# The causal mask of the diagonal tiles: a minimum on VectorE in place of mask products on TensorE

### What does this kernel compute?

```python
xn = layernorm(x)                                  # x: 2 x 2048 x 512, f32
Xn = layernorm(xn) * ln_g + ln_b
Q, K, V = Xn @ Wq + bq, Xn @ Wk + bk, Xn @ Wv + bv # 16 heads of 32
scores = einsum('bhqd,bhkd->bhqk', Q, K) / sqrt(32)
scores = where(causal, scores, -inf)
A = softmax(scores)
s = einsum('bhqk,bhkd->bhqd', A, V) @ Wo + bo
h = square(relu(xn @ ternary(w_fc).T))             # 512 to 1280
g = silu(h @ ternary(w_proj).T)
out = x + s * g
```

### Which lines change?

The identity and the mask in bf16 go, and so does the mask product. A constant f32 tile `keep_kq` (128 x 128) holds 1e30 where the key is not later than the query and 0 elsewhere. After the exponential of a diagonal tile, VectorE writes the minimum of the weights and this tile over the 128 x 128 block on the diagonal, for four heads in one instruction (128 x 512 elements). There is one such instruction for each diagonal key tile, 128 in all, issued in VectorE's order a step ahead of the products with the values. Those products, and the sums where they include a diagonal tile, wait for it.

```diff
+def masks_by(n):
+    return sum(len(ITEMS[m][2]) for m in range(n + 1) if ITEMS[m][2][0][0] >= JT * ITEMS[m][1])
...
                         for key, q0, at in parts:
                             to = st_ps[:, (HQ * n + h) % 3, at:at + G - q0]
-                            diagonal = key >= JT * g
                             last = nc.tensor.matmul(to, kb[0:98, u % 2, h, key * P:(key + 1) * P], qc[0:98, k % Q_RING, h, q0:G],
-                                                    start=True, stop=not diagonal)
-                            if diagonal:
-                                last = nc.tensor.matmul(to[:, 0:P], kept["identb"][:], kept["mask_kq"][:], start=False, stop=True)
+                                                    start=True, stop=True)
...
-                    pe.wait_ge(s_exp, HQ * n + HQ)
+                    if parts[0][0] >= JT * g:
+                        pe.wait_ge(s_masked, masks_by(n))
+                    else:
+                        pe.wait_ge(s_exp, HQ * n + HQ)
...
                 def add(n):
                     k, g, parts, _ = ITEMS[n]
                     pool.wait_ge(s_exp, HQ * n + HQ)
+                    if parts[0][0] >= JT * g:
+                        pool.wait_ge(s_masked, masks_by(n))
...
+                def mask(n):
+                    dve.wait_ge(s_exp, HQ * n + HQ)
+                    keep = kept["keep_kq"][:].rearrange("p (a n) -> p a n", a=1).to_broadcast([P, HQ, P])
+                    for key, q0, at in ITEMS[n][2]:
+                        w = w32[:, n % W_RING, :, at:at + P]
+                        nc.vector.tensor_tensor(w, w, keep, ALU.min).then_inc(s_masked, 1)
...
+                        if part == 0 and n + 1 < N and ITEMS[n + 1][2][0][0] >= JT * ITEMS[n + 1][1] and n >= -1:
+                            mask(n + 1)
```

More of the change, by code:

```diff
@@ L342, in _ @@
                 nc.gpsimd.memset(ones[:], 1.0).then_inc(s_zero, 1)
-                for t in (kept["ident16"], kept["identb"], kept["mask_kq"], kept["mask_qk"], minus16):
+                for t in (kept["ident16"], kept["mask_qk"], minus16):
                     nc.gpsimd.memset(t[:], 0.0).then_inc(s_zero, 1)
+                nc.gpsimd.memset(kept["keep_kq"][:], BIG).then_inc(s_zero, 1)
                 nc.gpsimd.memset(kept["half"][:], -0.5).then_inc(s_zero, 1)
-                pool.wait_ge(s_zero, 8)
-                for t in (kept["ident32"], kept["ident16"], kept["identb"]):
+                pool.wait_ge(s_zero, 7)
+                for t in (kept["ident32"], kept["ident16"]):
                     nc.gpsimd.affine_select(out=t[:], in_=t[:], compare_op=ALU.not_equal, fill=1.0, base=0,
@@ L351, in _ @@
                                         pattern=[[-1, P]], channel_multiplier=1).then_inc(s_ones, 1)
-                nc.gpsimd.affine_select(out=kept["mask_kq"][:], in_=kept["mask_kq"][:], compare_op=ALU.is_ge, fill=-BIG,
+                nc.gpsimd.affine_select(out=kept["keep_kq"][:], in_=kept["keep_kq"][:], compare_op=ALU.is_ge, fill=0.0,
                                         base=0, pattern=[[1, P]], channel_multiplier=-1).then_inc(s_ones, 1)
@@ L753, in item @@
                     last.then_inc(s_pj, 1)
-                pe.wait_ge(s_ones, 6)
+                pe.wait_ge(s_ones, 5)
                 pe.wait_ge(ld_vec, 80)
@@ L974, in attend_block @@
         s_av, s_oc = sem("s_av"), sem("s_oc")
-        s_add = sem("s_add")
+        s_add, s_masked = sem("s_add"), sem("s_masked")
         s_turn, s_taken = sem("s_turn"), sem("s_taken")
@@ L1468, in add @@
                     dve.wait_ge(s_exp, HQ * n + HQ)
+                    if parts[0][0] >= JT * g:
+                        dve.wait_ge(s_masked, masks_by(n))
                     if parts[0][0] == 1:
@@ L1526, in build @@
         kept = dict(
-            ident32=sb("ident32", [P, P], F32), ident16=sb("ident16", [P, P], F16), identb=sb("identb", [P, P], BF16),
-            mask_kq=sb("mask_kq", [P, P], BF16), mask_qk=sb("mask_qk", [P, G], BF16),
+            ident32=sb("ident32", [P, P], F32), ident16=sb("ident16", [P, P], F16),
+            keep_kq=sb("keep_kq", [P, P], F32), mask_qk=sb("mask_qk", [P, G], BF16),
             half=sb("half", [P, JT], F32),
```

### What did one profiled run look like?

The page is one execution under the profiler, slowest core; times in us unless marked ns, Lnnn a source line. Parts: engine busy times, 40 slices in busy tenths (PEclk is TensorE's granted clock), DMA queues, the critical chain, the costliest instruction groups (busy, mean ns, idle before and its releaser), DMA issues.

```text
span 1649.5 us, 28806 instructions
## 1 busy us (share of the span) xinstructions
PE 1592.3 (97%) x10801; PEld 737.0 (45%) x10801; DVE 1160.2 (70%) x2493; ACT 938.4 (57%) x1941; POOL 1056.0 (64%) x551
## 2 busy tenths in 40 slices
PE   6899998989999999999999999999999999998998
PEld 4555554534344444444444444444444444443433
DVE  6574545559877877877687778777776777675657
ACT  4355333326575666668576766665665657565640
POOL 2123335106894999499679949895989599985200
PEclk9899999989999999999999999999999999999999
DMA  5455453351013101310321032114213322211225
GB/s 200 150 154 189 137 186 105 122 160 40 33 30 103 36 30 39 78 43 24 88 58 36 14 103 94 62 48 133 68 55 94 87 81 68 77 40 65 84 83 179
DMA packets 118307, 143.44 MB, mean 87 GB/s; under 512 B 8580, under 2 KB 84376, under 8 KB 118168
## 3 DMA queue, kind: packets, MB, share of 16 engines
q1 hardware_dynamic: 118168, 141.60, 27.7%
HBM read 83.63 MB, written 57.67 MB: 86 GB/s over the span
## 4 chain that ended last, share of the span: by engine, by line
PE 60%; POOL 13%; DVE 3%; issue 2%; ACT 0%; DMA 0%; SPq 0%; POOLq 0%; DVEq 0%; ACTq 0%
PE o_ps L1176 13%; PE mx_ps L108 12%; PE st_ps L1140 12%; POOL acc L1370 11%; PE ff_ps L1241 7%; PE ff_ps L1225 6%; PE mx_ps L1194 4%; PE mx_ps L1210 4%; PE st_ps L1143 2%; PE mx_ps L1190 1%; DVE mx L118 1%; DVE den L1444 1%; POOL o L1381 1%; POOL s_tl L1376 0%; DVE acc L1475 0%
## 5 line engine op out<-in xcount | busy, mean ns | idle before, releaser
L1302 ACT ACTIVATE w<-st_ps 128x512 f32<-128x512 f32 (+1 forms) x1152 | 596.1, 571 | 383.4 <-PE st_ps L1140 212.1
L1370 POOL TENSOR_TENSOR acc<-acc,w 128x2048 f32<-128x2048 f32 x142 | 643.2, 4530 | 5.7
L118 DVE TENSOR_REDUCE mx<-mx_ps 128x1 f32<-128x512 f32 x752 | 502.8, 685 | 132.3 <-PE mx_ps L108 124.4
L108 PE MATMUL mx_ps<-kb,qc 96*128 96x512 f16 (+2 forms) x1232 | 423.0, 353 | 6.2 <-PEq L259 5.2
L1140 PE MATMUL st_ps<-qc,kb 98*128 98x512 f16 (+3 forms) x1280 | 355.7, 351 | 8.4 <-ACT w L1302 8.0
L1176 PE MATMUL o_ps<-w,vq 128*32 128x512 f32 (+3 forms) x2560 | 294.9, 542 | 0.0
L116 DVE CUSTOM_DVE_ANT_0 mx_ps<-mx_ps,mask_qk 128x128 f32<-128x128 f32 x480 | 235.8, 495 | 56.2 <-PE mx_ps L108 53.5
L1376 POOL TENSOR_TENSOR s_tl<-q,s_hd 128x256 f16<-128x256 f32 x160 | 111.6, 700 | 223.1 <-ACT s_hd L1331 223.0
L108 PEld LDWEIGHTS mx_ps<-kb,qc 96*128 96x128 f16 x1232 | 117.7, 97 | 216.3 <-DVE mx L118 68.3
L1140 PEld LDWEIGHTS st_ps<-qc,kb 98*128 98x128 f16 x1280 | 118.6, 99 | 163.4 <-ACT w L1302 91.3
L1225 PE MATMUL ff_ps<-xf,fc_T 128*128 128x256 f16 x1280 | 188.9, 272 | 0.0
(11 more groups left out here) (155 smaller groups left out, 1844.3 us busy)
## 6 DMA issues: line engine op xcount, KB each, us to landing
xin<-in_L_attn_X SPq DMA_DIRECT2D x8, 1024.0 KB, 6.9
qk_split<-qk_head SPq DMA_DIRECT2D x64, 128.0 KB
qk_split<-qk_tail SPq DMA_DIRECT2D x64, 128.0 KB
v_split<-v SPq DMA_DIRECT2D x32, 256.0 KB, 4.1
qc<-qk_split SPq DMA_DIRECT2D x32, 256.0 KB, 3.9
vq<-v_split SPq DMA_DIRECT2D x16, 512.0 KB, 5.2
xf<-xf_split SPq DMA_DIRECT2D x16, 512.0 KB, 3.7
gate<-g SPq DMA_DIRECT2D x32, 256.0 KB, 2.1
```

Of the source, the lines that this page charges most:

```text
L108: return nc.tensor.matmul(bank[:, 0:w], q[0:96, h, i * P:(i + 1) * P], k[0:96, h, 0:w], start=True, stop=True)
L118: return nc.vector.tensor_reduce(mx[:, k % 2, c, JT * h + i:JT * h + i + 1], bank[:, 0:w], AX.X, ALU.max)
L1302: nc.scalar.activation(w32[:, n % W_RING, h, 0:cols], st_ps[:, (HQ * n + h) % 3, 0:cols], ACT.Exp, scale=SCALE).then_inc(s_exp, 1)
L1370: nc.gpsimd.tensor_tensor(acc[:], first[:], w32[:, n % W_RING], ALU.add).then_inc(s_add, 1)
```

### How fast was the old version?

| What | Value |
|---|---|
| median of 3 runs | 1648.32 us (1648.27 to 1649.44) |
| the profiled execution's own time, and its span | 1651.32 us, 1649.5 us |
| TensorE busy | 1592.3 us, 97% |
| VectorE busy | 1160.2 us, 70% |
| ScalarE busy | 938.4 us, 57% |
| GpSimd busy | 1056.0 us, 64% |
| mask products L1143 | 512, busy 97.5 us |
| chain that ended last | TensorE 60%, GpSimd 13% (running sum L1370 11%) |

### What happened to the run time?

Slower: a run takes 5.3% more time than it did.

The change makes the kernel slower: 1737.12 us (1736.58 to 1738.71) against 1648.88 us (1648.27 to 1650.78) of the kernel before, measured beside it, a ratio of 1.0526 (95% interval 1.0512 to 1.0539), 88 us.

What follows compares the result with a forecast made beforehand. The prediction took TensorE to bound the kernel where the change acts, busy for 97% of the span. Its terms summed as 1648.3 - 29 + 16 = 1635 us; it predicted 1634 us, range 1620 to 1656 us.

Steps and rivals of the forecast that it cites:

- The gain on TensorE: 512 mask products leave TensorE, each worth about 57 ns by the spacing of starts: 29 us less, all on the path.
- The price of VectorE's added work: VectorE has no room at 840 to 850 us: some 2 us given back in each of 8 quads, 16 us.
- the stretch that was named: 840 to 850 us, VectorE busy 4.72 and 4.66 of 5 us: 2.8 us of minima meet 0.6 us free.
- The size of the minimum: 128 minima of 128 x 512 f32 on VectorE at 0.69 us each, from an add in SBUF of 692 ns: 89 us.
- GpSimd's sums wait for the minimum: At 840 to 850 us GpSimd is busy throughout and its sums wait for the diagonal tiles' minimum; nothing counted.
- The strongest way to slower: VectorE falls behind at every diagonal step, TensorE waits for banks or minima; half of 89 us on the path: 1663 us.

### Why was the prediction wrong?

The prediction was 1634 us (its sum gives 1635) in a range of 1620 to 1656; the kernel took 1737.12 us, against 1648.88 before. The step that failed is the duration of the minimum: 0.69 us, whatever GpSimd does. That alone costs 101 us. One other step came out right in its number and not in its place.

**The gain on TensorE was right.** It was put at 512 mask products x 57 ns = 29 us, from the spacing of starts in the timeline (0.06 us in the rows, 58 ns in the trace) and not from the 219 ns of each record. With mask products and minima both left out the kernel took 1622.0 us beside 1651.7 of before: 29.7 us.

**The price of VectorE's added work was right in size, for work that is not held up, and partly by luck.** It was put at 16 us, for 128 instructions of 0.69 us that find VectorE nearly full in one stretch of each quad, 840 to 850 us in the kernel before, and hold up TensorE 2 us there. With each minimum replaced by a maximum over the same block, of 677 ns, at the same place and with the same waiters, the kernel took 1635.7 us, 14 us above the one with neither. This is also nearly the time that was predicted for the change. But no time is lost in the stretch that was named: over what is 831 to 904 us in the kernel before, the kernel with these maxima falls no further behind the one without. In six of the 8 quads 1.3 us are lost at one matmul before it, at 830 us, where TensorE waits 1.12 us for VectorE's final maximum over the row maxima. That is once in a quad, as forecast, at another place and for another reason than the banks, and 7.8 us of the 14.

**The size of the minimum was wrong: 0.69 us was taken for what is 1.57 us in the mean.** The sum took its duration from an add of the same shape, 692 ns. That row is of adds that start at 1544.9 us or later, after GpSimd's last long sum (1501.29 us, 4.51 us long). The minima run beside sums of 4.5 us, have both inputs in SBUF, and are held up until the GpSimd instruction in flight is over: one that started at 561.77 us ended at 565.95, 0.55 us after a sum that ended at 565.40. Of the 66 minima that start beside a GpSimd instruction 62 end 0.54 to 0.56 us after it; the 62 that start beside none take 0.67 to 0.69 us. The median stayed 687 ns, the longest was 5002 ns, and the 128 of them were busy 197.8 us in place of 88. The prediction noted that GpSimd was busy through the whole stretch, and counted nothing for it. What it had in mind, that GpSimd's sums wait for the minimum, was indeed small, 3.7 us; the wait went the other way.

The trace of the kernel before held the sign, on both sides. VectorE's L548, in the first part, is a subtraction of two inputs in SBUF of the same 128x512 (kernel before):

```profile
L548 DVE TENSOR_TENSOR qk_tail<-qk,qk_head x64: 673/692/1091, 31.7 to 342.7; 128x512 f16<-128x512 f32 x64
```

Eight of the 64 take 1.08 to 1.09 us. Each of them starts while GpSimd's L393 is in flight and ends 0.54 us after it. On GpSimd's side, a product starts while VectorE does a sum of its own with both inputs in SBUF (timelines of VectorE, then of GpSimd, before):

```profile
1537.83 2.29 DVE L1475 TENSOR_TENSOR acc<-acc,w 128x2048 f32<-128x2048 f32 x1 [0.47 <-ACT w L1302]
```

```profile
1538.48 2.17 POOL L1376 TENSOR_TENSOR s_tl<-q,s_hd 128x256 f16<-128x256 f32 x1 [29.47 <-ACT s_hd L1331]
1541.32 0.67 POOL L1376 TENSOR_TENSOR s_tl<-q,s_hd 128x256 f16<-128x256 f32 x1 [0.67 <-ACT s_hd L1331]
```

The same product takes 2.17 us beside VectorE's sum and 0.67 us after it, and ends at 1540.65, 0.53 us after that sum (1537.83 + 2.29 = 1540.12).

**This waiting is the main cause of the slowdown.** The change costs 1737.1 us with the minimum, and 1635.7 with an instruction of the same length that has one input in SBUF and never takes over 686 ns: 101 us. That instruction also writes less, 128x4 in place of 128x512; but in the kernel after, VectorE's reciprocals of 128x128 (one input in SBUF, the result in SBUF) take 893 to 951 ns beside GpSimd's sums and 891 to 949 otherwise. The waiting was also taken away from the other side. With GpSimd's sums cut from 4530 to 453 ns, and the minimum left as it is, the change took 1635.6 us and the kernel before, with the same cut, 1640.2. The terms give 1648.9 - 29.7 + 13.7 + 101.4 = 1734 us. As each is a difference between two of these runs, they close by construction, but for the 3 us between the two measurements of the kernel before; the sum is no further proof.

**How 110 us of waiting on VectorE became 101 us of the kernel.** The row maxima go through three PSUM banks, which absorb most delays of VectorE by 0.7 us (128 of them cost 14 us in all), but not stalls of 2 to 5 us. The products of the row maxima waited 56.8 us for a bank, against 0.9 us before and 3.7 us with the maximum in the place of the minimum. Between the profiled executions with the minimum and with the maximum in its place, TensorE's idle time fell from 1734.9 - 1599.9 = 135.0 us to 1633.8 - 1564.1 = 69.7 us, 65 us of the difference: 53 at these banks, and 11.5 where a product of the feed-forward part waits for VectorE's `g`. The other 36 us are busy time for the same 10289 matmuls. The granted clock was 0.968 in place of 0.988: in the stretch from 884 to 888 us TensorE was busy for 1.26 us, and from 888 to 892 it was granted 0.50, the lower of its two levels. At that level it was busy for 99.6 us in all, against 35.2 us with the maximum. There the next of two score products of 512 columns starts 427 ns after the first, against 220 ns at the full clock. So half of the difference, 32 us, is an estimate of what the clock costs.

**The strongest way to slower had the right direction and the right waiters, and the wrong size and cause.** It had TensorE wait for banks or for the minima because half of VectorE's own 89 us comes onto the path, 1663 us. TensorE did wait for banks, but for minima that were held up; the own work cost 14 us. The products seldom waited for a minimum itself: 10.1 us of weight loads and 1.3 us of products.

The Trainium skill has this, on its page "SBUF — State Buffer", section "Who interferes with whom": a VectorE instruction with two SBUF inputs contends with a GpSimd instruction that reads SBUF, because its second input comes through a read interface that the two share, and one with at most one SBUF input (outside the two-port modes) does not. This case agrees on both: 5002 ns at the longest with two inputs, 686 ns with one. The same section says that `tensor_reduce` never contends on this chip; here the maximum over a block in SBUF stayed between 662 and 686 ns, also in the 75 of 128 that started beside a GpSimd instruction. The page's section "Summary: rules for kernel authors" says that the second of such a pair to issue is fully blocked until the first finishes. This case agrees nearly: the held-up minima ended 0.54 to 0.56 us after the GpSimd instruction, a little less than the 0.67 to 0.69 us that they take by themselves. That both engines can be the loser also shows: GpSimd's shorter product went from 700 to 764 ns in the mean with the minima added.

### What carries over to other kernels?

Before a duration of VectorE is taken from a row, look at where its inputs lie and at what GpSimd does at that time: with both inputs in SBUF beside long GpSimd instructions the wait can be several times the work (5002 ns for 687), and a median hides it. Look at the longest of a group too. A way to find it in a trace is to compare the end of the long instance with the end of GpSimd's instruction. Ask further how long a delay the buffers between two engines absorb; here a single stall of 4 us cost TensorE its idle time and, behind it, a stretch at half clock. And check a cost that came out right against its place: a number can be right where its reason is not.

### What did the runs show that was not expected?

- The wait is counted in VectorE's duration and not in its idle time: 197.8 us busy, 0.4 us idle before. A list of waits shows nothing of it, and VectorE's share of 76% looks like work.
- TensorE's gaps cost more than their own length: with the minimum in place of a maximum, 65 us more idle time came with 36 us more busy time for the same matmuls.
- GpSimd's running sums make up 11% of the chain that ended last in the kernel before, and cutting them to a tenth of their length gained 11.5 us, 0.7%. A share of that chain is not what a faster engine would return.
